# A bound on the scan state: blocks of four steps summed by TensorE in place of full scans

**Profiler page.** The page is one execution under the profiler, slowest core; times in us unless marked ns, Lnnn a source line. Parts: engine busy times, 40 slices in busy tenths (PEclk is TensorE's granted clock), DMA queues, the critical chain, the costliest instruction groups (busy, mean ns, idle before and its releaser), DMA issues. The chain is left out here.

```text
span 1307.8 us, 27291 instructions
## 1 busy us (share of the span) xinstructions
PE 1103.6 (84%) x8010; PEld 759.6 (58%) x8010; DVE 1085.9 (83%) x3493; ACT 746.6 (57%) x1505; POOL 353.1 (27%) x787
## 2 busy tenths in 40 slices
PE   2788888893999991567766869999999999999997
PEld 1566666673976661344444536666666666666665
DVE  4788888883976663789898879999999999999996
ACT  1444444440345541122222249999999999999996
POOL 0333333343200004344444232222222222222211
PEclk9799999996999995787677889999999999999999
DMA  6311111110012227012111211111111111111110
GB/s 187 90 55 53 56 57 57 57 57 33 26 46 82 82 73 261 15 51 85 48 49 49 65 33 37 38 46 38 45 38 46 39 45 38 46 38 46 38 46 10
DMA packets 79123, 75.29 MB, mean 58 GB/s; under 512 B 10585, under 2 KB 71538, under 8 KB 78978
## 3 DMA queue, kind: packets, MB, share of 16 engines
q1 hardware_dynamic: 74482, 64.10, 15.6%
q0 software_dynamic: 4496, 9.45, 2.3%
HBM read 42.52 MB, written 31.00 MB: 56 GB/s over the span
## 5 line engine op out<-in xcount | busy, mean ns | idle before, releaser
L1770 ACT ACTIVATE pr<-sm,nmx 128x512 f32<-128x512 f32 x512 | 356.0, 720 | 38.3 <-POOL nmx L1832 32.6
L1783 DVE CUSTOM_DVE_ANT_0 sm<-bank,mask 128x512 f32<-128x512 f32 x512 | 341.0, 685 | 35.3 <-PE bank L1720 22.3
L1739 PE MATMUL bank<-ident,pr 128*128 128x128 f32 x2048 | 319.5, 278 | 13.1 <-ACT pr L1770 7.5
L1739 PEld LDWEIGHTS bank<-ident,pr 128*128 128x128 f32 x2048 | 235.8, 141 | 122.2 <-issue 85.6
L1832 POOL TENSOR_SCALAR nmx<-mx 128x1 f32<-128x1 f32 x512 | 106.8, 209 | 408.9 <-DVE mx L1783 346.0
L1720 PE MATMUL bank<-kx,qx 72*128 72x512 bf16 x512 | 195.4, 382 | 3.5 <-PEq L1233 3.0
L1791 DVE COPY y_all<-bank 128x512 f32<-128x512 f32 x256 | 175.6, 686 | 1.4 <-PE bank L1739 1.4
L1752 ACT COPY y_all<-bank 128x512 f32<-128x512 f32 x256 | 146.3, 572 | 6.8 <-PE bank L1739 5.7
L1682 PE MATMUL bank<-y_all,vpad 128*32 128x256 f32 x2048 | 136.8, 385 | 0.9 <-DVE y_all L1791 0.9
L1317 POOL DMA_INDIRECT ffn<-ys_d,slots x64 | 63.1, 986 | 176.9 <-POOLq L939 158.6
L1367 PE MATMUL bank<-ew,x2T 128*128 128x512 f32 x128 | 83.4, 799 | 32.3 <-DVEq L1545 32.3
(11 more groups left out here) (284 smaller groups left out, 1854.0 us busy)
## 6 DMA issues: line engine op xcount, KB each, us to landing
qx<-q_d SPq DMA_DIRECT2D x128, 72.0 KB
kx<-k_d SPq DMA_DIRECT2D x128, 72.0 KB
mask<-mirror_d SPq DMA_DIRECT2D x16, 448.0 KB, 10.6
q_d<-parts SPq DMA_DIRECT2D x40, 128.0 KB, 2.4
xr<-xs_d SPq DMA_DIRECT2D x72, 64.0 KB, 1.8
ys_d<-yo SPq DMA_DIRECT2D x72, 64.0 KB, 1.7
xT_d<-xT SPq DMA_DIRECT2D x8, 512.0 KB, 2.6
dec_d<-dec_bc SPq DMA_DIRECT2D x8, 512.0 KB, 2.6
```

The lines of the kernel that those rows point to most:

```text
L1739: i = pe.transpose(bank_of(k)[:, kt * P:(kt + 1) * P], pr[:, k % 4, kt * P:(kt + 1) * P], ident[:])
L1770: nc.scalar.activation(pr[:, n % 4], sm[:, n % 4], ACT.Exp, bias=nmx[:, n % 4:n % 4 + 1]).then_inc(D["pr_ok"], 1)
L1783: nc.vector.tensor_tensor_reduce(sm[:, n % 4], banks[n % 3], mask[:, h, first:first + S], 1.0, -3e38, ALU.mult, ALU.max, mx[:, n % 4:n % 4 ...
```

**Old kernel.**

| what | value |
|---|---|
| time, median of 3 runs | 1310.91 us (1310.46 to 1313.4) |
| the profiled execution, its time and its span | 1309.54 us, 1307.8 us |
| eight sequences of the scan stage, about | 25 us to 305 us |
| VectorE busy between 95 and 130 us | 30.44 of 35 us |
| TensorE busy in the same stretch, granted clock | 29.90 of 35 us, 0.95 |
| ScalarE busy in the same stretch | 15.66 of 35 us |
| scan over 512 steps, VectorE, mean | 1.21 us |
| maximum over 128x512, VectorE, mean | 0.68 us |
| 8 instructions of the diagonal product at 123.99 and at 128.73 us | 1.35 us, 1.00 us |
| no matrix product runs | 302.4 to 321.4 us |

**Computes.**

```python
dA = jnp.minimum(jnp.exp(dt * A[None, None, :]), 0.99)
def step(h, inp):
    x_t, B_t, C_t, dA_t = inp
    dBx = jnp.einsum('bhp,bn->bhpn', x_t, B_t)
    h = jnp.clip(dA_t[:, :, None, None] * h + dBx, -10.0, 10.0)
    y_t = jnp.einsum('bn,bhpn->bhp', C_t, h)
    return (h, y_t)
```

**Patch.** Steps are taken in blocks of four. TensorE sums the squares of x and B over each block by products with a 0/1 matrix (`in_block`), and sums the logarithms of the decays likewise. ScalarE takes the squares in the row layout and the exponential of the summed logarithms. VectorE scans over the 128 block ends (x and B in one scan of 256 columns for each half of the heads), adds the undecayed sum of the following block, and takes the maximum in the same instruction. The emitted x, its square, the broadcast decays, the four full scans, their sixteen turns and four maxima go. The slow branch gets its inputs from spilled rows and turns them itself. The maximum across partitions is taken by two turns on TensorE in place of a reduction on GpSimd; four small loads (`d_col`) move to the start of the kernel.

```diff
+                sp.dma_start(in_block[:], ins["in_block"]).then_inc(wts, 16)
+                for h in range(NH):
+                    dst = d_col[HD * (h % 2):HD * (h % 2 + 1), h // 2:h // 2 + 1]
...
# TensorE
-                    for j, (w, k) in enumerate(((w_zx[:, DI:DI + P], 0), (w_zx[:, DI + P:], 1),
-                                                (w_bb[:].rearrange("p a n -> p (a n)"), 6),
-                                                (w_cc[:].rearrange("p a n -> p (a n)"), 7))):
+                    for w, k in ((w_bb[:].rearrange("p a n -> p (a n)"), 6), (w_cc[:].rearrange("p a n -> p (a n)"), 7)):
                         pe.matmul(banks[k][:], w, xhT[:], start=True, stop=True).then_inc(em_ps, 1)
...
-                    pe.wait_ge(decay_ok, b + 1)
                     for half in range(2):
                         for t in range(NT):
                             for j in range(2):
                                 h = 2 * half + j
-                                i = pe.matmul(banks[2 + half][HD * j:HD * (j + 1), t * P:(t + 1) * P],
-                                              decay[:, t, h:h + 1].broadcast_to([P, HD]), ident[:],
-                                              start=(t == 0), stop=True, skip_group_check=True)
-                        i.then_inc(dbc_ps, 1)
+                                i = pe.matmul(banks[3][HD * j:HD * (j + 1), half * P + t * (P // BLK):half * P + (t + 1) * (P // BLK)],
+                                              la[:, t, h:h + 1].broadcast_to([P, HD]), in_block[:], start=True, stop=True)
+                    i.then_inc(fade_ps, 1)
+                    pe.wait_ge(sq_ok, b * 2 + 2)
+                    for k in range(3):
+                        for t in range(NT):
+                            cols = slice(k * P + t * (P // BLK), k * P + (t + 1) * (P // BLK))
+                            if k == 1:
+                                for j in range(2):
+                                    pe.matmul(banks[2][NS * j:NS * (j + 1), cols], bc2[:, t], in_block[:], start=True, stop=True)
+                            else:
+                                i = pe.matmul(banks[2][:, cols], xs2[:, t, k // 2 * P:(k // 2 + 1) * P], in_block[:], start=True, stop=True)
+                    i.then_inc(sum_ps, 1)
...
-                        for t in range(NT):
-                            i = pe.transpose(banks[2 + c % 2][:, t * P:(t + 1) * P], scan_out[:, c, t * P:(t + 1) * P], ident[:])
-                        i.then_inc(scT_ps, 1)
# ScalarE
-                    for j, k in ((0, 0), (1, 1)):
-                        act.wait_ge(em_ps, b * 4 + j + 1)
-                        nc.scalar.copy(xT[:, j], banks[k][:]).then_inc(em_ok, 1)
-                    for j, k in ((0, 0), (1, 1)):
-                        nc.scalar.activation(xT2[:, j], banks[k][:], ACT.Square).then_inc(em_ok, 1)
...
-                    nc.scalar.activation(bT2[:], banks[6][:], ACT.Square).then_inc(em_ok, 1)
...
                     nc.scalar.activation(e_tail[:], tail[:], ACT.Exp).then_inc(etail_ok, 1)
-                    for half in range(2):
-                        act.wait_ge(dbc_ps, b * 2 + half + 1)
-                        nc.scalar.copy(dec_bc[:, half], banks[2 + half][:]).then_inc(dbc_ok, 1)
+                    act.wait_ge(sum_ps, b)
+                    act.wait_ge(zx_ok, b * 2 * NT + 2 * NT)
+                    nc.scalar.activation(xs2[:], xs[:], ACT.Square).then_inc(sq_ok, 1)
+                    nc.scalar.activation(bc2[:], bcd[:, :, 0:NS], ACT.Square).then_inc(sq_ok, 1)
+                    act.wait_ge(fade_ps, b + 1)
+                    act.wait_ge(reach_ok, b + 1)
+                    of_la = banks[3][:, 0:2 * P].rearrange("p (a k) -> p a k", a=2)[:, :, 1:]
+                    nc.scalar.activation(fade[:, :, :, 1:], of_la.unsqueeze(2).broadcast_to([P, 2, 2, P - 1]), ACT.Exp).then_inc(fade_ok, 1)
# VectorE
-                        nc.vector.tensor_tensor_scan(scan_out[:, c], dec_bc[:, half], bT2[:] if c % 2 else xT2[:, half], 0.0,
-                                                     ALU.mult, ALU.add).then_inc(scan_ok, 1)
+                    def reached(half):
+
+                        dve.wait_ge(fade_ok, b + 1)
+                        dve.wait_ge(sum_ps, b + 1)
+                        sums = banks[2][:, half * P:half * P + 2 * P]
+                        own.now(nc.vector.tensor_tensor_scan(ends_at[:, half].rearrange("p k n -> p (k n)"),
+                                                             fade[:, half].rearrange("p k n -> p (k n)"), sums, 0.0, ALU.mult, ALU.add))
+                        for k in range(2):
+                            i = own.did(nc.vector.tensor_tensor_reduce(reach[:, half, k, 1:], sums[:, k * P + 1:(k + 1) * P],
+                                                                       ends_at[:, half, k, 0:P - 1], 1.0, -3e38, ALU.add, ALU.max,
+                                                                       peak[:, (half + k) % 2, b, half:half + 1]))
+                        own.after(i)
+                        dve.sem_inc(gap, 1)
...
-                    decayed_sums(0)
-                    decayed_sums(1)
                     dve.wait_ge(g_ok, b + 1)
                     masked_product(0)
                     for c in range(NT):
-                        if c < 2:
-                            decayed_sums(c + 2)
...
-                        peak_of(c)
+                        if c < 2:
+                            reached(c)
# behind the eight sequences
-                nc.gpsimd.partition_all_reduce(peak_all[:], peak1[:], P, bass.bass_isa.ReduceOp.max).then_inc(G["peak_all"], 1)
...
+                for k in range(2):
+                    i = pe.transpose(banks[0][0:2 * NB, k * P:(k + 1) * P], peak[:, k].rearrange("p b a -> p (b a)"), ident[:])
+                i.then_inc(G["peak_ps"], 1)
+                pe.wait_ge(G["bound_ok"], 1)
+                pe.transpose(banks[1][0:1, 0:2 * NB], bound[:, 2:3], ident[0:2 * NB, 0:2 * NB]).then_inc(G["all_ps"], 1)
```

More of the change, by code:

```diff
@@ L41 @@
 MASKED = -1e30
-DVE_A1, DVE_A2 = 32, 49
+DVE_A1, DVE_A2 = 32, 53
 DVE_CY, DVE_C1, DVE_C2 = 5, 41, 46
 REGION = NB * S + P
-DVE_FIRST, COUNTS_AT, IDX_AT, FFN_AT = 12, 18, 33, 24
+DVE_FIRST, COUNTS_AT, IDX_AT, FFN_AT = 13, 18, 33, 24
 ROWS = E * (REGION + P)
@@ L51 @@
 PACK = 8
+BLK = 4
 WTS_C = 17
@@ L183, in two_layers_kernel @@
         ident_b = sb("ident_b", [P, P], BF16)
-        peak = sb("peak", [P, NB, 2, NT * 2])
+        peak = sb("peak", [P, 2, NB, 2])
         y_bn = sb("y_bn", [P, TT, 6])
@@ L209, in two_layers_kernel @@
         e_base = sb_early("e_base", [P, E])
+        in_block = sb_early("in_block", [P, P // BLK])
+        d_col = sb_early("d_col", [P, 2])
         e_rows = sb_early("e_rows", [P, E])
@@ L229, in two_layers_kernel @@
         d_row = sb_early("d_row", [P, NH, HD])
-        xT_d = dram("xT_d", (NB, P, 2, S))
-        dec_d = dram("dec_d", (NB, P, 2, S))
+        xs_rows_d = dram("xs_rows_d", (NB, P, NT, DI))
+        dec_rows_d = dram("dec_rows_d", (NB, P, NT, NH))
         bc_d = dram("bc_d", (NB, NT, P, 2 * NS))
@@ L255, in two_layers_kernel @@
             sem_a(n) for n in ("la_ok", "decay_ok", "cum_ps", "ect_ok", "ncum_ok", "etail_ok"))
-        dbc_ps, dbc_ok = sem_a("dbc_ps"), sem_a("dbc_ok")
+        sq_ok, sum_ps, fade_ps, fade_ok, reach_ok = (sem_a(n) for n in ("sq_ok", "sum_ps", "fade_ps", "fade_ok", "reach_ok"))
         g_ok, g_ps, l_ps, l_ok, m_ok, xw_ok, xd_ok = (sem_a(n) for n in ("g_ok", "g_ps", "l_ps", "l_ok", "m_ok", "xw_ok", "xd_ok"))
@@ L260, in two_layers_kernel @@
         rt_ps, rt_sh, rt_ex, rt_done = (sem_a(n) for n in ("rt_ps", "rt_sh", "rt_ex", "rt_done"))
-        scan_ok, scT_ps, pk_ok, sent = sem_a("scan_ok"), sem_a("scT_ps"), sem_a("pk_ok"), sem("sent")
+        sent = sem("sent")
         gap = sem("gap")
@@ L278, in two_layers_kernel @@
             bcd = wb("bcd", [P, NT, 2 * NS + NH])
-            xT = wb("xT", [P, 2, S])
-            xT2 = wb("xT2", [P, 2, S])
+            xs2 = wb("xs2", [P, NT, DI])
+            bc2 = wb("bc2", [P, NT, NS])
             bT = wb("bT", [P, S])
-            bT2 = wb("bT2", [P, S])
             cT = wb("cT", [P, S])
@@ L301, in two_layers_kernel @@
             state = wb("state", [P, 2, DI])
-            scan_out = wb("scan_out", [P, 4, S])
-            dec_bc = wb("dec_bc", [P, 2, S])
+            fade = wb("fade", [P, 2, 2, S // BLK])
+            ends_at = wb("ends_at", [P, 2, 2, S // BLK])
+            reach = wb("reach", [P, 2, 2, S // BLK])
             xnc = wb("xnc", [P, S])
-            pk = wb("pk", [P, 4, NT * 2])
             rt = Router(wb, "rt")
@@ L332, in _ @@
                 sp.dma_start(e_rows[:], ins["e_rows"]).then_inc(wts, 16)
+                sp.dma_start(in_block[:], ins["in_block"]).then_inc(wts, 16)
+                for h in range(NH):
+                    dst = d_col[HD * (h % 2):HD * (h % 2 + 1), h // 2:h // 2 + 1]
+                    d_h = ins["Dparam"]
```

(96 more changed lines are left out.)

**Estimate beforehand.** The prediction took VectorE to set the pace of the scan stage, with TensorE's wait for the squares delaying it after the change. 1310.9 + 18 (eight sequences) − 7.5 (end) + 1 (loads) = 1322 us, between 1300 and 1338.

**Outcome.** The kernel now needs 2.2% more time.

The changed kernel takes 1340.14 us (median, 1336.97 to 1344.15) against 1310.68 us before: 1.0225 times as long, 95% interval 1.0192 to 1.0259.

A forecast was written before the change was run, and what follows sets the result against it.

The forecast's parts named there:

- 18 us for eight sequences: Scan stage: +2.3 us a sequence, from +0.7 us for the changed order and 1.6 us for slow TensorE products.
- VectorE is relieved of 4.4 us a sequence by busy time: Scan stage: some 7.3 us of scans, maxima and products leave VectorE, 2.9 us of half-length scans and sums come.
- TensorE is idle for some 6.6 us until the squares are there: Scan stage: TensorE idle from 113 to 119.6, as ScalarE squares only behind the exponential of the tails.
- the order of the work puts the first masked product 2 us later: Scan stage: sums (2.8 us) ahead of decay matrices, exponentials and gram copy put it at 125.3 instead of 123.27.
- the loop behind it brings the sequence back to +0.7 us: Loop behind the first masked product: wins in scans and maxima leave a sequence only about 0.7 us longer.
- the lower clock costs another 1.6 us: TensorE's sums and decay matrices run slowly after idleness, like products taking 1.35 us instead of 1.00: 1.6 us a sequence.
- the end gets 7.5 us shorter: Stage end: 11.7 us from first maximum to next stage's first product, nearly all GpSimd reduction, shrink to about 4.
- five more loads cost 1 us at the start: Kernel start: five added loads lengthen it by about 1 us.

**Why the prediction was right in its direction and wrong in size.**

The main cause: in each sequence TensorE stands 6.8 us for squares that ScalarE does only behind the tails, is granted half its clock by then, and has the block sums ahead of the decay matrices. The first masked product of VectorE, which waited for nothing before, comes 10.98 us behind the tails (VectorE's `tail`, the input of ScalarE's exponential) instead of 5.33, and a sequence takes 39.80 us on average instead of 34.54. With the squares done earlier and TensorE's remaining wait filled with idle products, all other work unchanged, the kernel took 1277.9 us instead of 1340.1, 2.5% less than before the change; with the sums moved behind the decay matrices and the gram product alone it took 1290.5 us. So neither the sums nor the other new work made it slower, but where they stand, and the clock that this cost.

The prediction's sum was 18 us for eight sequences, less 7.5 us at the end, plus 1 us at the start: 1322 us, at most 1338. Measured were 1340.1 us.

- That VectorE is relieved of 4.4 us a sequence by busy time, and that its wait for the first masked product eats this: right. A new half of scan and maxima took 1.44 us (104.70 to 106.14 us) where 1.45 was estimated, and VectorE's busy time in a sequence fell by 4.66 us (29.97 to 25.31) without making it shorter.
- That TensorE is idle for some 6.6 us until the squares are there, and that the order of the work puts the first masked product 2 us later: right at full clock. It was idle for 6.81 us. The sums, put at 2.8 us, took 2.5 at the full clock. The 0.22 us for one of their products with full weights came from no row; such a product took about 0.24, one with 64-wide weights 0.07 instead of 0.12. With TensorE's wait filled by 32 unused products and the order kept, the product came, in a sequence in which the full clock held, 7.19 us behind the tails (130.32 - 123.13) against 5.33, 1.9 us later.
- That the loop behind it brings the sequence back to +0.7 us: too hopeful. In the four filled sequences at the full clock it was +1.3 us (35.87 - 34.54). From the first masked product to the next tails 28.76 us were needed in the one just named, 0.4 less than before, where 1.3 less was forecast.
- That the lower clock costs another 1.6 us: this is the step that failed. It measured 3.9 us a sequence (39.80 - 35.87), 2.3 us more, or 18.6 us in eight. That the clock would fall was right; the term was mis-sized. The prediction took the slow-down from one group of eight instructions that took 1.35 us instead of 1.00; only part of that group had run at the lower clock (granted clock 1.00 from 123.95 to 124.60 us, 0.56 from there to 125.40 us). At the lower clock the whole chain of sums, decay matrix and gram product takes 8.40 us instead of 4.47, 1.9 times as long, and every link of it was on the path.
- That the end gets 7.5 us shorter: right at that place (17.16 to 9.54 us), but a second term was missing. The reduction on GpSimd had a second price 200 us later, a standstill of 7.19 us in front of that engine's next elementwise operation. With only the end changed, the kernel before took 1299.2 us, 12 us less than it had (ratio 0.9885 to 0.9943).
- That five more loads cost 1 us at the start: the first tails came 0.65 us later.

The terms as measured, 0.65 + 8 x 5.26 - 7.6 = 35.1 us, give the lag of 35.1 us that the traces show at the next stage's first product; 5.2 us of it came back later, which leaves the 29.9 us between the spans. Of the 18 us that the forecast fell short, the clock makes 18.6 and the loop 5; the second price of the reduction, which the prediction did not have, took 5.2 off again, so that the miss came out smaller by luck. Without what it did at its end, the change would have cost some 42 us (an estimate, 29.5 + 12.0).

Not settled is why the clock held in some sequences and fell in others of one and the same run; no run here separates that from where in time a sequence happens to lie.

**What to carry to other kernels.**

When work is moved from a busy engine to one with slack, follow the new chain from its last input: put the producer (here two squares) where its inputs are ready, not where the code it replaces stood, and put what no one waits for soon behind what someone waits for. Where the new place makes TensorE wait, price all that follows it on the path at both clock levels: here the new order at the full clock cost 1.3 us a sequence, net of what VectorE was relieved of, and the lower clock 3.9 more. With both put right a sequence took 31.84 us, against 34.54 before the change. A reduction of 128 numbers, one a partition, was cheaper by a turn on TensorE and a maximum on VectorE than on GpSimd, by 12 us here (ratio 0.9914, 0.9885 to 0.9943).

**What the runs showed of the hardware that was not expected.**

- A short wait can be enough for the lower clock to hurt. Behind 2.27 us of waiting, in six sequences of the run with the squares moved up, the first eight instructions of the sums took 1.22 to 1.91 us and the last eight 1.92 us, instead of 1.03 to 1.08. Behind 5.79 us of dense products and a gap of 1.53 us the rate fell in the middle of the sums in one sequence and held in another. Useless products in the gap of 2.27 us made the kernel 22.6 us faster.
- The GpSimd reduction across partitions was followed by a standstill without any instruction in the profile, 7.19 us in front of that engine's next elementwise operation, 200 us later; indirect loads and a memset had run on that engine in between. In front of the reduction the profile shows 15.25 us without an instruction, 9.4 of them behind the end of the maximum that it takes in (310.01 to 319.40 us), though the reduction itself is shown with 0.38 us. The Trainium skill, "GPSIMD Engine Reference", section "2.1 Instruction dispatch", tells of a load of about 6 us at the first call of a freshly loaded routine that shows no instruction; the 7.19 us are of that size, but that they are such a load is not shown by any run here.
